# A decoder layer's last four tiles: the second norm's moments on ScalarE, and the gates ahead of the last mixing

**Trace summary.** One profiled execution on the slowest core, in us unless ns is written; L12 is line 12 of the kernel. 1 busy time (PEld: TensorE's weight loads), 2 busy tenths in 40 slices (PEclk: granted clock), 3 DMA queues, 4 the chain that ended last, 5 costly groups with the idle time before them and its releaser, 6 DMA issues.

```text
span 308.7 us, 5650 instructions
## 1 busy us (share of the span) xinstructions
PE 301.8 (98%) x1660; PEld 260.9 (85%) x1660; DVE 245.5 (80%) x835; ACT 211.6 (69%) x678; POOL 168.3 (55%) x169
## 2 busy tenths in 40 slices
PE   8999999999999999999999999999999999999992
PEld 6699989988888888888888888888888888898781
DVE  2867867989989898779778987878898788594583
ACT  3576777777788887676766576766656685668272
POOL 1875467758474676778675436436454352431132
PEclk9999999999999999999999999999999999999997
DMA  7562032124160211121111100111010010000002
GB/s 232 172 230 59 17 104 80 56 89 123 38 204 34 70 36 68 36 68 34 37 35 36 34 25 12 34 35 36 34 36 29 7 35 2 1 2 1 34 34 70
DMA packets 11006, 17.91 MB, mean 58 GB/s; under 512 B 1248, under 2 KB 3808, under 8 KB 10976
## 3 DMA queue, kind: packets, MB, share of 16 engines
q1 hardware_dynamic: 10544, 17.15, 17.6%
q10 hardware_dynamic: 432, 0.39, 0.4%
HBM read 16.49 MB, written 1.05 MB: 57 GB/s over the span
## 4 chain that ended last, share of the span: by engine, by line
PE 96%; DMA 2%; DVE 1%; POOLq 0%; issue 0%; SPq 0%; ACT 0%; POOL 0%
PE bank_y L323 15%; PE bank_q L323 14%; PE bank_v L323 14%; PE bank_k L323 13%; PE bank_o L450 7%; PE bank_s L420 7%; PE bank_s L418 5%; PE bank_o L452 5%; PE bank_o L435 2%; PE bank_o L436 2%; DMA rope<-x_T_dram 2%; PE bank_v L555 1%; PE bank_v L522 1%; PE bank_v L487 1%; PE bank_v L559 1%; PE bank_v L538 1%
## 5 line engine op out<-in xcount | busy, mean ns | idle before, releaser
L1014 ACT ACTIVATE probs<-masked,nmin 128x128 f32<-128x128 f32 x128 | 50.4, 395 | 58.6 <-issue 30.1
L1238 POOL TENSOR_TENSOR qk_lo<-stage,qk_hi 128x512 fp32r<-128x512 f32 x31 | 39.9, 1287 | 79.9 <-ACT qk_hi L978 79.9
L741 DVE CUSTOM_DVE_ANT_0 masked<-bank_s,mask 64x128 f32<-64x128 f32 (+1 forms) x192 | 50.4, 288 | 1.4
L1254 POOL TENSOR_TENSOR qr<-rope 128x512 f32<-128x512 f32 x32 | 41.4, 1294 | 3.9 <-DVE rope L730 3.9
L1254 POOL TENSOR_TENSOR kr<-rope 128x512 f32<-128x512 f32 x32 | 41.5, 1296 | 1.7 <-DVE rope L730 1.7
L1024 ACT ACTIVATE probs<-probs,rinv 128x128 f32<-128x128 f32 x128 | 40.8, 391 | 0.7 <-DVE rinv L762 0.2
L726 DVE TENSOR_TENSOR rope<-bank_q,cosT 128x512 f32<-128x512 f32 x32 | 22.1, 691 | 16.6 <-PE bank_q L323 12.5
L420 PE MATMUL bank_s<-kr,qr 128*128 128x192 f32 x128 | 31.4, 327 | 0.0
L323 PE MATMUL bank_v<-v_hi,x_hi 128*128 128x512 f32 (+1 forms) x72 | 29.6, 411 | 0.0
L766 DVE TENSOR_TENSOR head_lo<-bank_o,head_hi 128x512 fp32r<-128x512 f32 x32 | 22.1, 692 | 8.1 <-ACT head_hi L1004 7.3
L323 PE MATMUL bank_q<-x_hi,qk_hi 128*128 128x512 f32 x60 | 26.1, 434 | 0.0
(11 more groups left out here) (231 smaller groups left out, 821.6 us busy)
## 6 DMA issues: line engine op xcount, KB each, us to landing
stage<-w_qk_dram SPq DMA_DIRECT2D x31, 256.0 KB, 2.9
stage<-w_v_dram SPq DMA_DIRECT2D x8, 256.0 KB, 2.8
stage<-w_o_dram SPq DMA_DIRECT2D x8, 256.0 KB, 2.9
acc<-x_T_dram SPq DMA_DIRECT2D x3, 512.0 KB, 5.0
rope<-x_T_dram SPq DMA_DIRECT2D x2, 256.0 KB, 4.1
acc<-ctx_T_dram SPq DMA_DIRECT2D x2, 256.0 KB, 5.0
out_dram<-acc SPq DMA_DIRECT2D x2, 256.0 KB, 3.4
ffn_w<-ffn_T_dram SPq DMA_DIRECT2D x1, 392.0 KB, 4.0
```

The costliest lines, as they stand in the source:

```text
L741: return dve.tensor_tensor_reduce(cols(masked[rows, b, o:o + S0]), scored, cols(mask[rows, o:o + S0]), -SCALE, 3e38, ALU.add, ALU.min, nmi ...
L1014: last = act.activation(probs[:, u % 2, b, o], masked[:, b, o], ACT.Exp, bias=nmin[:, b, c:c + 1], scale=-1.0, accum_out=rsum[:, 2 * b + c ...
L1238: pool.tensor_tensor(qk_part(qk_lo, u), staged(u % 2), qk_part(qk_hi, u).bitcast(F32), ALU.subtract).then_inc(lo_done[u % 2], 1)
L1254: pool.tensor_tensor(dst[:, u % 2, :], rope[:, n, :], rope[:, n + 1, :], ALU.add).then_inc(rotated, 1)
```

**Starting point.**

| | us |
|---|---|
| time, median of 3 (lowest, highest) | 311.14 (311.06, 311.4) |
| the profiled execution: its time | 310.72 |
| the profiled execution: its span | 308.7 |
| TensorE busy in the span | 301.8 (98%) |
| VectorE busy | 245.5 (80%) |
| ScalarE busy | 211.6 (69%) |
| GpSimd busy | 168.3 (55%) |

**Computes.**

```
x = layernorm(x + attention(x))          # 16 heads of 128, window 64, rotary positions
x = layernorm(x + cross(x, ctx))         # x mixed along its 256 channels by a softmax matrix of ctx
x = layernorm(x + ffn(x))                # dense 256x256, plus 16 * a low-rank term gated by the top 2 of 8 experts
layernorm(x) = (x - mean(x)) / sqrt(var(x) + 1e-5)
ffn: out = x W^T;  p = softmax(x G^T);  top 2 of p, renormalised -> cw
     out + 16 * einsum(einsum(x, A) * cw, B)
```

**Modification.** VectorE no longer takes moments of the second sums of tiles 4 to 7. ScalarE squares the rows instead, scaled by 256^-0.5, and accumulates their sum into the place of the variance. TensorE's order of work on the tiles changes, and ScalarE's with it.

```diff
+        squares = sb("squares", [P, DM])
...
             cross_mix(T5)
+            x2_transposes(T4)
             cross_mix(T6)
+            x2_transposes(T5)
+            gates(T4)
             x1_rows(T6, (1,)).then_inc(x1_ready, 1)
             x1_rows(T7, (1,)).then_inc(x1_ready, 1)
-            x2_transposes(T4)
-            x2_transposes(T5)
+            gates(T5)
             cross_mix(T7)
-            gates(T4)
-            gates(T5)
             x2_transposes(T6)
+            dense(T4, 0)
             x2_transposes(T7)
-            dense(T4, 0)
             gates(T6)
+            dense(T5, 0)
             gates(T7)
-            dense(T5, 0)
             lora_transposes(T4)
             lora_transposes(T5)
             dense(T6, 0)
...
-            for first, second in ((T4, T5), (T6, T7)):
-                last_ln1_sums(first)
-                last_ln1_sums(second)
-                ln2_sums(first)
-                ln2_sums(second)
+            for part in (T4, T5, T6, T7):
+                last_ln1_sums(part)
             gate_weights(T45, gate_ranks(T45))
             gate_weights(T67, gate_ranks(T67))
...
+            def mean_square(part):
+
+                i = part[0]
+                act.wait_ge(x2_summed, end(part))
+                act.activation(squares[:, :], acc[:, i, :], ACT.Square, scale=DM ** -0.5,
+                               accum_out=moments[:, 1, i, 1:2]).then_inc(ln_moments[1], 1)
...
             copy_mixed(T4)
+            mean_square(T4)
             copy_mixed(T5)
+            copy_x2T(T4)
+            mean_square(T5)
+            copy_x2T(T5)
             copy_mixed(T6)
-            copy_x2T(T4)
-            copy_x2T(T5)
-            copy_mixed(T7)
             copy_gates(T4)
             copy_gates(T5)
+            mean_square(T6)
+            copy_mixed(T7)
+            mean_square(T7)
             copy_x2T(T6)
             copy_x2T(T7)
             gate_exps(T45)
```

**Effect.** Change in run time: +0.18%.

The changed kernel took 311.58 us (median of 12 runs, 311.29 to 312.05) against 310.92 us for the kernel before (12 runs, 310.57 to 311.55). The ratio is 1.0018, with a 95% interval of 1.0011 to 1.0026: slower by about 0.56 us (the medians differ by 0.66 us). The profiled execution took 311.32 us with a span of 309.3 us, 0.60 us more than the one before.

What follows compares the result with a forecast made beforehand. The prediction took TensorE to bound the last 20 us, with its work reordered but not reduced. It added one term, 0.25 us for late last LoRA transposes, to 311.14 us: 311.4 us, range 310.7 to 312.0.

Steps and rivals of the forecast that it cites:

- TensorE is the limit: Last 20 us, after the last output projection: waits stay on TensorE; its work is reordered, VectorE loses some 2.3 us.
- The squares cost ScalarE about 0.55 us each: Four squares with a sum on ScalarE: about 2.2 us in a stretch where it was busy 5.1 of 9.1 us.
- no table load: ScalarE's squares: Square evicting Exp's table would cost 1.3 us per load and pass 312.5 us; given 7%.
- The exponentials of tiles 4 and 5 come late: ScalarE's gate exponentials queue until about 297.25 instead of 296.45; weights of tiles 4 and 5 end near 299.0.
- the sum's one term of 0.25 us: Tail on TensorE: last LoRA transposes, with 0.2 to 0.3 us to spare, come about 0.25 us late, everything behind them too.
- The way to the faster side: Squares cost ScalarE only 0.38 us, exponentials keep their place, last LoRA weights come 0.5 us sooner: 310.6 us; faster given 15%.

Runs made afterwards that it cites:

- all three moves: The change with tiles 4 and 5's exponentials before tile 7's transposed copy, tile 7's square after it, dense(T5, 0) behind tile 7's gates: 311.19 us, ratio 1.0007.

**Why the prediction was right in its time and only partly in its mechanism.**

The forecast was 311.4 us, 0.25 us more than before, in a range of 310.7 to 312.0. Measured were 311.58 us, a ratio of 1.0018 (1.0011 to 1.0026), about 0.56 us more than before. So less than half of the change was forecast. That the time came within 0.2 us is partly luck: the forecast started from 311.14 us, the median of three runs, and twelve runs of the kernel before give 310.92 us.

**Main cause of the outcome.** The loss lies in the end, the stretch from TensorE's first x1 transpose to VectorE's last scaling, which grew from 15.58 to 16.05 us. TensorE bounds most of it with a fixed amount of work, and the new order makes it wait more, about 0.67 us in place of 0.17 us. The order alone, with no square on ScalarE, made the end 16.29 us and the ratio 1.0024 (1.0016 to 1.0033); the squares alone, in the old order, left it at 15.56 us and 0.9998 (0.9990 to 1.0007), so the order costs the time and the squares by themselves do not. The order alone loses it on a path of its own, over VectorE's moments of tile 7, which the change takes away; which waits cost the change its time is read from its chain of waits and from the runs that moved single pieces. The following table adds up what the chain of waits shows above the shortest duration that each piece has in any of these traces: 0.22 us for the two transposes of a tile, 0.46 us for a tile's gates, 0.22 us for the first two LoRA transposes, 0.43 us for the first low-rank product, 0.12 us for the last LoRA transposes up to ScalarE's copy. (The LoRA transposes are those of the low-rank inputs that VectorE has weighed by the gates.)

| kernel | tile 4 transposes | gates | first LoRA transposes | after that | sum | end | end less sum |
|---|---|---|---|---|---|---|---|
| before | 0 | 0 | 0.17 | 0 | 0.17 | 15.58 | 15.41 |
| squares alone | 0 | 0 | 0.17 | 0 | 0.17 | 15.56 | 15.39 |
| the change | 0.05 | 0.32 | 0.25 | 0.05 | 0.67 | 16.05 | 15.38 |
| dense(T5, 0) behind the last gates | 0.05 | 0.35 | 0.23 | 0 | 0.63 | 16.00 | 15.37 |
| exponentials earlier | 0.05 | 0.32 | 0 | 0.31 | 0.68 | 16.05 | 15.37 |
| exponentials earlier, square of tile 7 later | 0.05 | 0.08 | 0 | 0.31 | 0.44 | 15.82 | 15.38 |
| all three moves | 0.05 | 0.35 | 0 | 0 | 0.40 | 15.76 | 15.36 |

The last column stays within 0.05 us: whatever is moved, the end is about 15.4 us of work that stays (some 12.7 us of it on TensorE, the rest the last norm on the other engines) plus TensorE's waits. That is bookkeeping of one chain for each kernel; that the waits are the cause is shown as far as the runs took them away: with two of ScalarE's pieces moved, 0.23 us of waits went and the end fell by 0.23 us, and with a third move on TensorE 0.27 and 0.29 us. (In the order alone, and with the square of tile 7 moved alone, the chain leaves TensorE for a while, so that they have no row; there the end was 16.29 and 16.00 us.)

**TensorE is the limit, and the change takes no work from it: right, and 2.3 us less on VectorE bought nothing in the old order.** With the four moment pairs gone from VectorE and nothing else reordered, the end took 15.56 us against 15.58 us. VectorE idled 1.47 us for the gates instead. In the new order VectorE's load did count: with the moments left on VectorE the end was 16.29 us, 0.24 us longer than in the change.

**The squares cost ScalarE about 0.55 us each, and no table load: a little too much, and right.** A square took 0.42 us and its accumulator read 0.19 us, but both overlap with what stands around them: from the square's start at 296.29 us to the next copy's start at 296.70 us is 0.41 us. The whole trace holds one table load, of 1283 ns, as before. The Trainium skill, "ScalarE: Activation LUTs", section "Table sets: the hidden batching unit", says that cheap functions such as copy and relu lie in every set; it doesn't name Square there, and this trace shows that Square beside Exp brought no further load.

**The exponentials of tiles 4 and 5 come late, so the LoRA weights do: right in its times, wrong as the one cause.** They were forecast to start at 297.25 us on the clock of the trace before and started at 297.32 us on it (297.45 less the 0.13 us by which the changed trace's end begins later). VectorE's ranking of the gates of tiles 6 and 7, forecast at 299.1 us (298.61 us before), started at 299.40 us on it: the forecast let it start as soon as VectorE was done with tiles 4 and 5, and it waited another 0.27 us for the gates of tile 7. The first LoRA transposes were loaded 9.28 us into the end against 8.85 us. But with the exponentials alone moved ahead, VectorE's weighing started 0.49 us earlier and the end stayed at 16.05 us.

**The step that failed: the sum's one term of 0.25 us, for the LoRA transposes alone.** The forecast had TensorE wait 0.2 to 0.3 us at the first LoRA transposes, and the last ones come 0.25 us late behind the late ranking. The first wait had that size, 0.25 us, but 0.17 us of it was there before, so it added 0.08 us. The last LoRA transposes came 0.43 us late (12.30 us into the end against 11.87), but only 0.05 us of that was a wait of their own; the rest had been lost before them. What the forecast put at nothing was the wait of the gates of tile 6, 0.25 us, for a transposed copy that ScalarE made only after the mix's copy and the square of tile 7; and smaller losses of 0.05 us at the first transposes and 0.07 us at the gates of tiles 4 and 5, which no run took apart. Together that is 0.50 us, and 0.47 us were measured in the end. With the exponentials earlier and that square later the end fell to 15.82 us; moving that square alone gave only 16.00 us, since the time won was waited for again at the LoRA transposes.

**The way to the faster side (cheap squares, exponentials in their place): 310.6 us was out of reach.** The square of tile 7 did cost little more than a copy, 0.41 us, but the exponentials lost their place. And even with the squares placed in ScalarE's idle time and all else as before, nothing was won, because the first gates and not VectorE's moments set when the ranking begins.

What stays open: of the 0.47 us, three moves together won back 0.29 us; the other 0.18 us is put down to waits by the chain alone. A kernel that keeps the new order and has none of the four kinds of wait was not run, nor was one with the new order and the moments on VectorE behind the first ranking. The ends come from one traced execution of each kernel; the squares alone and the kernel before agree to 0.02 us in it, and for the change and the seven other kernels the difference in the end and the one that the ratio of the times gives agree within 0.11 us.

**What to carry to other kernels.**

Where one engine has work without a gap, count its waits and not the load of the others: relieving VectorE by 2.3 us was worth nothing in the old order, and the change, whose reorder made TensorE wait in three more places, cost 0.47 us. In another order the answer can differ: with the new one the same relief was worth 0.24 us. Walk a new order along the bound engine, and at each instruction ask what it needs and what stands in front of that on the other engine's queue; here a square of 0.41 us put ahead of a copy made TensorE wait 0.25 us. Repairing one of several waits in a row moves the loss to the next one: single moves gave back 0.00 to 0.05 us, two together 0.23 us, three 0.29 us.

**What the runs showed of the hardware that was not expected.**

TensorE's busy column hid its waits. It read 4.00 of 4.00 us in the middle stretch of both kernels, and the wait of 0.25 us showed only as a longer piece of gates in the chain (0.71 us in place of 0.46), as an idle 0.22 us ahead of a weight load, and in the weight loads' busy time (3.37 in place of 3.57 us). The order of work differs between those two, but with the new order and two pieces of ScalarE's moved so that this wait was gone, the weight loads took 3.59 us in the same four microseconds of the end.
